# Sorting 200,000 edges with adjacent operands and chunks of 1,152 edges instead of 896

## The edit

A chunk has `JT` = 9 times 128 edges a column instead of 7, so there are 22 turns instead of 28, and `KP` = 120 places instead of 104. Each turn takes `XB` = 3 node blocks instead of 2, so 17 turns have blocks instead of 25. `KEPT` = 3 chunks of flags are kept from the first pass instead of 10. `piece`, `spread`, `place` and `owned` lose their innermost dimension of 8 columns: the elements that one product reads now lie side by side. The values that VectorE compares or multiplies them with are stored twice in a row (`[..., 2]`), so that its innermost dimension still has adjacent bytes. The product with `row_f` reads adjacent bytes and writes PSUM with a stride instead. On TensorE `turn` goes ahead of `tree` and `products` behind the second half of the sort; ScalarE's and VectorE's order follow. The transposes use two PSUM banks. `R` is cleared in two transfers, the second queued behind the sort.

```diff
-JT = 7
+JT = 9
-XB = 2
+XB = 3
-KEPT = 10
+KEPT = 3
-KP = 104
+KP = 120
-ZEROS = 400
+ZEROS = 512
+UNDER = 26
...
-        fields = alloc(sorting, "fields", [P, NQ * JT, NF, CH], BF16)
+        fields = alloc(sorting, "fields", [P, ECP, NF, 2], BF16)
...
-        piece = [alloc(sorting, f"piece{k}", [P, JT, P, CH], BF16) for k in range(2)]
-        spread = [alloc(sorting, f"spread{k}", [P, JT, RUN, NF, CH], BF16) for k in range(2)]
+        piece = [alloc(sorting, f"piece{k}", [P, BATCH, P], BF16) for k in range(2)]
+        spread = [alloc(sorting, f"spread{k}", [P, BATCH, NF, RUN], BF16) for k in range(2)]
...
-        owned = [alloc(sorting, f"owned{k}", [P, KP, CH], F16) for k in range(2)]
+        owned = [alloc(sorting, f"owned{k}", [P, CH, P], F16) for k in range(2)]
...
+            def zero_sums(lo, hi):
+                sp.dma_start(R[:, lo:hi, :]..., zeros[:, None, 0:D * 2].to_broadcast([P, hi - lo, D * 2])).then_inc(r_zero, 16)
...
-                    sp.dma_start(R[:, :, :]..., zeros...).then_inc(r_zero, 16)
+                    zero_sums(UNDER, NB + 1)
...
             sp.dma_start(raws[0][:, 0:FIRST, :], table[:, 0:FIRST, :]).then_inc(first_in, 16)
+            zero_sums(0, UNDER)
             load_slots(0)
...
-                pe.matmul(ps[1][:, 0:NB * CH], lhsT=ones_h[0:1, :], rhs=row_f[q % 2][0:1, :, :].rearrange("a c b -> a b c"),
+                pe.matmul(ps[1][:, 0:NB * CH].rearrange("p (b c) -> p c b", c=CH), lhsT=ones_h[0:1, :], rhs=row_f[q % 2][0:1, :, :],
...
-                    last = pe.matmul(ps[1][0:KP, NB * CH + c:NB * CH + c + 1], lhsT=owned[q % 2][:, :, c],
+                    last = pe.matmul(ps[1][:, NB * CH + c:NB * CH + c + 1], lhsT=owned[q % 2][:, c, :],
...
-                        last = pe.matmul(ps[2 + half][:, o:o + RUN * NF], lhsT=piece[q % 2][:, j, :, c],
-                                         rhs=spread[q % 2][:, j, :, :, c], start=(j == 0), stop=(j == JT - 1))
+                        last = pe.matmul(ps[2 + half][:, o:o + RUN * NF], lhsT=piece[q % 2][:, j * CH + c, :],
+                                         rhs=spread[q % 2][:, j * CH + c, :, :].rearrange("p f r -> p (f r)"), start=(j == 0), stop=(j == JT - 1))
...
                 owners(q)
                 if q + 2 < NQ:
                     ranks(q + 2)
+                if q < NX:
+                    turn(q)
                 if q + 1 < NQ:
                     tree(q + 1)
+                if q:
+                    sort(q - 1, 1)
                 if q < NX:
                     products(q)
-                if q:
-                    sort(q - 1, 1)
-                if q + 1 < NX:
-                    turn(q + 1)
...
-                low3, high3 = [a[:, :].rearrange("p (j c) -> p j c", c=CH)[:, :, None, :] for a in (low_b, high_b)]
+                low4 = low_b[:, :, None, :].to_broadcast([P, BATCH, RUN // 2, 2])
+                high4 = high_b[:, :, None, :].to_broadcast([P, BATCH, KP // 2, 2])
...
-                seq(dve.tensor_tensor(out=piece[k][:, :, 0:KP, :], in0=high3.to_broadcast([P, JT, KP, CH]),
-                                      in1=iota_k[:, None, :, :].to_broadcast([P, JT, KP, CH]), op=ALU.is_equal))
+                seq(dve.tensor_tensor(out=piece[k][:, :, 0:KP], in0=high4, in1=iota_k[:, None, :].to_broadcast([P, BATCH, KP]), op=ALU.is_equal))
...
-            dve.wait_ge(r_zero, 16)
+            dve.wait_ge(r_zero, 32)
```

More of the change, by code:

```diff
@@ L235, in program @@
         gcol = alloc(early, "gcol", [P, 1])
+        zeros = alloc(early, "zeros", [P, ZEROS], BF16)
         sorting = ExitStack()
@@ L244, in program @@
         iota_b = alloc(sorting, "iota_b", [P, NB, CH], BF16)
-        iota_k = alloc(sorting, "iota_k", [P, KP, CH], BF16)
-        iota_r = alloc(sorting, "iota_r", [P, RUN, CH], BF16)
+        iota_k = alloc(sorting, "iota_k", [P, KP], BF16)
+        iota_r = alloc(sorting, "iota_r", [P, RUN], BF16)
         fresh = alloc(sorting, "fresh", [P, STREAMS, BLANKS])
@@ L255, in program @@
         k16 = alloc(sorting, "k16", [P, 2])
-        zeros = alloc(sorting, "zeros", [P, ZEROS], BF16)
         bkt = alloc(sorting, "bkt", [P, ECP], BF16)
-        fields = alloc(sorting, "fields", [P, NQ * JT, NF, CH], BF16)
+        fields = alloc(sorting, "fields", [P, ECP, NF, 2], BF16)
         raw = ExitStack()
@@ L265, in program @@
         raw.close()
-        piece = [alloc(sorting, f"piece{k}", [P, JT, P, CH], BF16) for k in range(2)]
-        spread = [alloc(sorting, f"spread{k}", [P, JT, RUN, NF, CH], BF16) for k in range(2)]
+        piece = [alloc(sorting, f"piece{k}", [P, BATCH, P], BF16) for k in range(2)]
+        spread = [alloc(sorting, f"spread{k}", [P, BATCH, NF, RUN], BF16) for k in range(2)]
         marks = alloc(sorting, "marks", [P, JT, NB, CH], F16)
-        place = alloc(sorting, "place", [P, JT, RUN, CH], BF16)
+        place = alloc(sorting, "place", [P, BATCH, RUN], BF16)
         same = alloc(sorting, "same", [P, DUP, DUP, CH], F16)
@@ L275, in program @@
         row_f = [alloc(sorting, f"row_f{k}", [P, CH, NB], F16) for k in range(2)]
-        first_t = alloc(sorting, "first_t", [P, NQ, CH], BF16)
+        first_t = alloc(sorting, "first_t", [P, NQ, CH, 2], BF16)
         leap_t = alloc(sorting, "leap_t", [P, NQ, CH], F16)
-        owned = [alloc(sorting, f"owned{k}", [P, KP, CH], F16) for k in range(2)]
+        owned = [alloc(sorting, f"owned{k}", [P, CH, P], F16) for k in range(2)]
         tot = alloc(sorting, "tot", [P, STREAMS, BLANKS])
@@ L284, in program @@
         pos = alloc(sorting, "pos", [P, BATCH])
-        low_b = alloc(sorting, "low_b", [P, BATCH], BF16)
-        high_b = alloc(sorting, "high_b", [P, BATCH], BF16)
+        low_b = alloc(sorting, "low_b", [P, BATCH, 2], BF16)
+        high_b = alloc(sorting, "high_b", [P, BATCH, 2], BF16)
         xin = [alloc(sorting, f"xin{k}", [P, XB, D]) for k in range(2)]
@@ L328, in program @@
         vaug = h1[:, :, :].rearrange("p t d -> p (t d)")[:, 0:2 * KC * (P + 4)].rearrange("p (a c e) -> p a c e", a=2, c=KC)
+        higher = alloc(early, "higher", [P, 608])
         R = alloc(early, "R", [P, NB + 1, D])
@@ L596, in _ @@
             load_group(1)
+            def zero_sums(lo, hi):
+                sp.dma_start(R[:, lo:hi, :].rearrange("p a d -> p (a d)").bitcast(BF16).rearrange("p (a w) -> p a w", w=D * 2),
+                             zeros[:, None, 0:D * 2].to_broadcast([P, hi - lo, D * 2])).then_inc(r_zero, 16)
             for q in range(NQ):
@@ L605, in _ @@
                     sp.wait_ge(z_ready, 1)
-                    sp.dma_start(R[:, :, :].rearrange("p a d -> p (a d)").bitcast(BF16).rearrange("p (a w) -> p a w", w=ZEROS),
-                                 zeros[:, None, :].to_broadcast([P, (NB + 1) * D * 2 // ZEROS, ZEROS])).then_inc(r_zero, 16)
+                    zero_sums(UNDER, NB + 1)
             for s in range(STREAMS):
@@ L778, in _ @@
                                pattern=[[-1, P]], channel_multiplier=1)
-            pool.iota(iota_k[:, :, :], [[RUN, KP], [0, CH]], base=HIGHS, channel_multiplier=0, allow_small_or_imprecise_dtypes=True)
-            pool.iota(iota_r[:, :, :], [[1, RUN], [0, CH]], base=0, channel_multiplier=0, allow_small_or_imprecise_dtypes=True)
+            pool.iota(iota_k[:, :], [[RUN, KP]], base=HIGHS, channel_multiplier=0, allow_small_or_imprecise_dtypes=True)
+            pool.iota(iota_r[:, :], [[1, RUN]], base=0, channel_multiplier=0, allow_small_or_imprecise_dtypes=True)
             seq(pool.memset(fresh[:, :, :], 1.0))
+            for k in range(2):
+                pool.memset(owned[k][:, :, KP:P], 0.0)
             pool.memset(fresh[:, :, 0:1], 0.0)
@@ L987, in turn @@
                     for j in range(xblocks(n)):
-                        last = pe.transpose(ps[4][:, (c * XB + j) * P:(c * XB + j + 1) * P], xn1[:, j, c * P:(c + 1) * P], ident[:, :])
+                        last = pe.transpose(ps[(4, 7)[c]][:, j * P:(j + 1) * P], xn1[:, j, c * P:(c + 1) * P], ident[:, :])
                 last.then_inc(tr_done, 1)
@@ L1008, in _ @@
             pe.matmul(ps[6][0:NB, 0:1], lhsT=gspan[:, 0, :], rhs=ident[:, 0:1], start=True, stop=True).then_inc(planned, 1)
-            turn(0)
             pe.wait_ge(plan_done, 3)
@@ L1269, in split_fields @@
                 if f < 2:
-                    halves = ec[:, :].bitcast(BF16).rearrange("p (n c h) -> p h n c", c=CH, h=2)
-                    act.activation(fields[:, :, f, :], halves[:, f, :, :], ACT.Copy).then_inc(fields_done, 1)
-                else:
-                    number = (eb, ea)[f - 2][:, :].bitcast(I32).rearrange("p (n c) -> p n c", c=CH)
-                    act.activation(fields[:, :, f, :].bitcast(I16), number, ACT.Copy, bias=float(MARK_HALF)).then_inc(fields_done, 1)
+                    half = ec[:, :].bitcast(BF16).rearrange("p (n h) -> p h n", h=2)[:, f, :]
+                    act.activation(fields[:, :, f, :], half[:, :, None].to_broadcast([P, ECP, 2]), ACT.Copy).then_inc(fields_done, 1)
```

(55 more changed lines are left out.)

## The program it belongs to

```python
xn = _layernorm(x, axis=-1)
support = xn @ weight
msgs = edge_weight[:, None] * support[dst]
agg = jax.ops.segment_sum(msgs, src, num_segments=6250)
gnn = jax.nn.relu(agg + bias + xn)
x = x + gnn + _L0_mix_ref(xn[None], ...)[0]
x = x + _L0_ffn_ref(_layernorm(x, axis=-1)[None], ...)[0]
```

## Where the time went without the edit

| | before |
|---|---|
| median of 3 runs | 3174.45 us (3167.12 to 3175.63) |
| profiled execution, its time | 3165.51 us |
| profiled execution, its span | 3163.5 us |
| PE busy | 2542.9 us (80%) |
| VectorE (DVE) busy | 1876.4 us (59%) |
| ScalarE (ACT) busy | 1314.7 us (42%) |
| GpSimd (POOL) busy | 2197.4 us (69%) |
| first gather of the walk issued at | 573.81 us |

### Its profile

The page is one execution under the profiler, slowest core; times in us unless marked ns, Lnnn a source line. Parts: engine busy times, 40 slices in busy tenths (PEclk is TensorE's granted clock), DMA queues, the critical chain, the costliest instruction groups (busy, mean ns, idle before and its releaser), DMA issues.

```text
span 3163.5 us, 38207 instructions
## 1 busy us (share of the span) xinstructions
PE 2542.9 (80%) x10904; PEld 1886.3 (60%) x10904; DVE 1876.4 (59%) x4413; ACT 1314.7 (42%) x3032; POOL 2197.4 (69%) x2102
## 2 busy tenths in 40 slices
PE   6998999577777787787787787886876865799997
PEld 2777887354544455555564554554654643688887
DVE  7555565455555656756757657658657546665522
ACT  3333331354444343443444344444443431455543
POOL 1565777777777777777777777777777774466653
PEclk9766675799898799898898898988998876799999
DMA  3114110544445345445444454454454347566552
GB/s 120 39 37 112 41 35 13 109 124 118 124 112 127 103 116 132 116 119 130 118 117 127 117 122 117 120 128 116 118 126 117 105 122 266 147 135 139 123 105 43
DMA packets 423050, 352.34 MB, mean 111 GB/s; under 512 B 255094, under 2 KB 364348, under 8 KB 422716
## 3 DMA queue, kind: packets, MB, share of 16 engines
q0 software_dynamic: 105664, 244.72, 28.8%
q1 hardware_dynamic: 308156, 97.08, 13.9%
q10 hardware_dynamic: 9024, 8.11, 0.7%
HBM read 284.10 MB, written 59.99 MB: 109 GB/s over the span
## 4 chain that ended last, share of the span: by engine, by line
POOL 28%; PE 21%; issue 12%; DVE 10%; DMA 9%; DVEq 1%; ACT 0%; POOLq 0%; SPq 0%; ACTq 0%
POOL rows L830 25%; PE ps L1048 6%; PE ps L1122 6%; DMA rows<-support,t_dst 4%; DMA out<-y_w,zt 4%; DVE R L1758 3%; PE ps L1114 2%; POOL out L872 2%; PE ps L1238 2%; PE ps L1226 2%; PE ps L1082 1%; POOL routed L851 1%; PE ps L1094 1%; PE ps L1095 1%; DVE xnT L1818 1%
## 5 line engine op out<-in xcount | busy, mean ns | idle before, releaser
L830 POOL DMA_INDIRECT rows<-support,t_dst x1624 | 1576.4, 971 | 494.9 <-issue 470.5
L1048 PE MATMUL ps<-rows,hot 128*128 128x256 f32 x3248 | 927.9, 435 | 402.9 <-DMA rows<-support,t_dst 270.8
L1758 DVE TENSOR_TENSOR R<-R,ps 128x256 f32 x1624 | 682.4, 420 | 692.1 <-PE ps L1048 483.3
L1048 PEld LDWEIGHTS ps<-rows,hot 128*128 128x128 f32 x3248 | 663.5, 215 | 650.0 <-DMA rows<-support,t_dst 365.7
L1409 ACT ACTIVATE hot<-is_low,t_w 128x128 f32<-128x128 bf16 x1624 | 690.9, 514 | 183.8 <-DVE is_low L1743 96.0
L807 POOL DMA_INDIRECT slots<-rec,st_pos x224 | 330.2, 1474 | 226.2 <-ACT rec L1320 132.7
L872 POOL DMA_INDIRECT out<-y_w,zt x105 | 166.2, 1583 | 166.0 <-DMA out<-y_w,zt 95.7
L967 PE MATMUL ps<-spread,piece 128*128 128x64 bf16 x1568 | 199.2, 302 | 5.1 <-ACT rec L1320 5.1
L1238 PE MATMUL ps<-w_all,h_t 128*128 x840 | 195.2, 386 | 1.7 <-DVE y_w L2098 1.7
L967 PEld LDWEIGHTS ps<-spread,piece 128*128 128x128 bf16 x1568 | 191.6, 146 | 8.2 <-ACT rec L1320 5.4
L1226 PE MATMUL ps<-zt_t,w_sel 128*128 128x256 f32 (+1 forms) x912 | 193.7, 366 | 2.1 <-ACT zt_t L1488 2.1
(11 more groups left out here) (296 smaller groups left out, 2966.4 us busy)
## 6 DMA issues: line engine op xcount, KB each, us to landing
rows<-support,t_dst POOLq DMA_INDIRECT x1624, 2.7
zt<-routed SPq DMA_DIRECT2D x48, 268.0 KB, 3.1
xa<-in_x SPq DMA_DIRECT2D x24, 512.0 KB
w_all<-in_L_ffn_W SPq DMA_DIRECT2D x16, 512.0 KB, 10.5
R<-zeros SPq DMA_DIRECT2D x1, 6400.0 KB, 29.9
xin<-in_x SPq DMA_DIRECT2D x24, 256.0 KB
support<-sup_sb ACTq DMA_DIRECT2D x24, 256.0 KB
xf<-in_x SPq DMA_DIRECT2D x12, 512.0 KB
```

The source lines that it names most:

```text
L830: pool.indirect_dma_start(out=rows[h][:, j, :], out_offset=None, in_=support, in_offset=bass.IndirectOffsetOnAxis(ap=t_dst[a][:, col:col + ...
L1048: last = pe.matmul(ps[q][:, t * D:(t + 1) * D], lhsT=hot[o][:, q * 2 + t, :], rhs=rows[h][:, q * 2 + t, :], start=True, stop=True)
L1758: dve.tensor_tensor(out=there, in0=there, in1=ps[q][:, t * D:(t + 1) * D], op=ALU.add).then_inc(carried, 1)
```

## Measured

Faster: a run takes 2.6% less time than it did.

| | before | after |
|---|---|---|
| median (8 runs each) | 3169.26 us | 3086.14 us (3079.88 to 3090.04) |
| ratio | | 0.9736, 95% interval 0.9721 to 0.975 |
| span of the profiled execution | 3163.5 us | 3088.2 us |
| first scatter, last scatter issued at | 93.6, 567.6 us | 95.1, 481.9 us |
| first gather of the walk issued at | 573.8 us | 488.2 us |

The kernel is 83 us faster. From the first to the last scatter the sort takes 386.8 us in 22 turns, 17.6 us each, where it took 474.0 us in 28 turns. The difference of 87.2 us is more than that of the two profiled spans, 75.3 us; 1.5 us are lost ahead of the sort and 10.3 us behind it.

A forecast was written before the change was run, and what follows sets the result against it. TensorE was taken to bound the old sort; afterwards TensorE needed 16 to 18 us a turn, GpSimd 17 to 18. At 17.9 us, 22 turns save 84 us, about 6 are given back: 3,096 us, range 3,050 to 3,152.

The forecast's parts named there:

- 17.9 us a turn for 22 turns: In the edge sort: 22 turns of 17.9 us make 394 us against 478, 84 us less.
- 6 us given back: Outside the sort's turns: wider fields in the opening stage and half the clearing moved before the slot loads cost about 6 us.
- GpSimd at 17 to 18 us a turn: In the sort: GpSimd's eight scatters were expected to need 17 to 18 us a turn, with longer blocking behind VectorE's comparison.
- TensorE at 16 to 18 us a turn: In the sort: sorting products fall from 7.1 to about 5 us, other products grow about 4; TensorE needs 16 to 18.
- So I blame the strided reads: Sorting and row products: strided reads make them slow; adjacent bytes give 60 to 80 ns a product, 0.4 us a row.
- VectorE losing its rate: VectorE's comparison on repeated pairs: about 9 us, a turn over 24, kernel about 3,235 us; chance of slower 0.09.

## Afterwards

### Why the prediction was right, and where its reasons were not

**The main cause of the gain** is that the sort takes 22 turns of 17.6 us, paced by GpSimd's scatters, instead of 28 turns of 16.9 us, paced by TensorE: 387 us against 474 from first to last scatter. Each half of the change gives a part of it. The larger chunks with no operand adjacent brought the kernel from about 3,170 to 3,124.9 us; the new layout with the old chunks, to 3,138.1 us; both together to 3,086.1 us. The gains of 46 and 33 us add up to nearly the 83 measured. Both of these runs also had the new order of the engines, which was not run apart, so what it is worth is open. In the first of them TensorE's granted clock over the sort was 0.79 against 0.67 before, and an estimate from one group of products, 11 of 224 columns in 2.21 us before and 11 of 288 columns in 1.51 us there, puts about 29 us of the 51 that its sort saved down to that.

**The time** was forecast as 3,096 us within 3,050 to 3,152, and was 3,086. The sum rested on 17.9 us a turn for 22 turns, less 6 us given back. The turn measured 17.6 us. The sum started from 3,174 us, the median of three executions; eight give 3,169.

**GpSimd at 17 to 18 us a turn** was the term that came true, with 17.6. The forecast took it from a scatter of 4.02 us behind VectorE's comparison, where others took about 1 us, and from the comparison growing from 3.19 to 4.7 us; it gave no sum for the eight scatters, and it did not say whether GpSimd or TensorE would set the pace. The comparison took 4.65 us, and a scatter that started in it took 3.77 us against 0.99 alone. Cutting that comparison into four instructions, with the same elements, took the mean scatter from 1.68 to 1.54 us and the kernel down by 28 us to 3,058 us. That shows both that GpSimd sets the pace and that long VectorE instructions hold it up. The Trainium skill says of this ("SBUF — State Buffer", section "SBUF: two separate sides") that VectorE and GpSimd share a port pair that one of them holds for a whole instruction, and that a transfer issued from GpSimd then waits for its descriptors. The trace agrees with the wait for a whole instruction: the scatter ended 0.86 us after the comparison. It does not agree on which instructions do this. The page ties the trap of such transfers to VectorE's two-port modes; the comparison here is an instruction with two SBUF inputs, which the page counts only against GpSimd work that reads SBUF. Here the measurement decides; which step of a scatter is held up, no run shows.

**TensorE at 16 to 18 us a turn** was too high by far: it was busy about 10.8 us a turn (207.94 of 340 us, at 17.6 us a turn). Three terms of about 6 us together were off. The sorting product was put at 60 to 80 ns with adjacent bytes and took 34, so that the sort of a turn cost 2.4 us and not 5. The products with `owned`, 1.58 us a turn before and 0.34 after, were not in the forecast at all. The remaining products were to grow by 4 us at half clock and grew by about 1.4, by the busy time that is left: nine products with `onehot` took 1.65 us at a granted clock of 1.00, where seven had taken 2.44 us at 0.50. The error cost nothing because GpSimd's term had nearly the same size. That is luck: with TensorE's term alone the time would have come out as well, for a reason that did not hold.

**"So I blame the strided reads"**, said of the sorting product and of the row product, is the step that failed as a cause of the kernel's time. The strides do set the pace of the product: 127 ns with both operands strided, 64 with the weights alone, 34 with neither, all at a granted clock of 1.00. But at 1152 edges a chunk that pace is hidden: with both strided again TensorE was 93% busy and the kernel took 3,088.7 us. What mattered there was the rest. Putting back `owned` (120 weight columns read 16 bytes apart, 1.81 us for eight products against 0.36) together with the strided read of `row_f` (1.05 us against 0.50) left TensorE no idle time in the sort and took the kernel up by 36 us to 3,124.9 us. The two were not run apart; by their durations `owned`, which the forecast did not name, has the larger share, 1.45 us a turn against 0.55. Nor was the step of `owned` told from its width: the change also pads it to 128 columns. The Trainium skill ("TensorE: Matmul & The Clock Gate", section "Weight-path perf modes — Fast Weight Load (FWL) and DoubleRow") states that the fast load of weights is on when there are 128 of them and they are not fp32. No run here shows which of the two it was. The durations point to the width: with 128 strided weights a sorting product took 64 ns, with the 120 of `owned`, at the same step, one took 226 ns at a granted clock of 0.77.

**VectorE losing its rate** on operands repeated in pairs, the way to slower, did not happen: 8640 elements in 4.65 us are 1.86 a ns, against 1.83 before.

**The 6 us given back** were of the right kind and too few in the profiled executions, where 11.8 us were lost outside the sort. The first scatter came 1.5 us later, and from the first gather to the end it took 10.3 us more. Half of the clearing of the sums, now queued ahead of the slot loads, delayed the first product of the walk: it started 35.1 us after the first gather, where it had started after 20.8 us. With the clearing queued behind those loads the product came after 20.3 us, and the kernel took 3,083.1 us, within the noise of 3,086.1; how much of the delay reaches the end is open.

### What to carry to other kernels

When one engine is relieved, look for the engine that stood close behind it, and price the change by that one: here, with the old chunks, the new layout and order cut TensorE's busy share from 93% to 60%, and the time by 1%. Where GpSimd issues transfers and sets the pace, the longest VectorE instruction is part of its price; cutting it up can pay even though VectorE's own work grows. Test each operand's layout by itself: with the larger chunks the product with most of TensorE's busy time was not one whose layout had to change. When two variants differ in TensorE's time, read the granted clock of both before crediting the edit.

### What the hardware showed that I had not expected

- Of the 93 ns that strides cost a product of 128 weights and 64 columns, making the moving operand adjacent first gave back two thirds: with a step of 16 bytes in both a product took 127 ns, with adjacent columns 64, with adjacent weights as well 34. The moving operand strided alone was not run.
- The product with `row_f` halved, 1.06 to 0.50 us, when its read became adjacent and its write to PSUM strided instead. The strided read took 1.06 us at a granted clock of 0.50 and 1.05 us at 1.00.
- Two of eight scatters left out saved 2.4 us a turn, not the 4 us of their mean and its issue: the other six grew from 1.68 to 2.02 us. That VectorE's instructions fill more of the shorter turn (83% against 78%) fits, and is not tested.
